# RWKV layer between two halves of a mixture of experts: packed inputs, a written-out order for each engine, and one normalisation moved to ScalarE

## What was changed

- Inputs are packed on the host, so that each partition reads one contiguous stretch: `x` (and the output) by partition, an expert's gate, up and down weights in one row, the shared expert's and router's weights already transposed in one tensor, the RWKV weights and vectors in one tensor. The transposes of weights on TensorE and their copies on ScalarE go. The rows in DRAM for the experts are interleaved by expert, and tokens are numbered so that a partition's 16 rows of the output lie together.
- SyncE waits for the list of left-over blocks first, fetches four of their weights and then the rows; a left-over block takes two transfers where it took three. The experts' output rows are worked out in seven groups rather than two.
- The shared expert's chunks stand among the routing steps in both fronts. The router of a batch waits for the one-hot of the batch before, where it waited for its slots; logits and ranks have banks of their own.
- The lists with lags are replaced by a written order of steps for each engine, with the second front in it.
- The normalised input of the RWKV block (`block_input`) goes from GpSimd's tensor_scalar to ScalarE's activation with scale and bias; the small operations on variances go from GpSimd to VectorE.
- ScalarE runs a one-column Silu at the start.

The diff, cut to its core:

```diff
+    AHEAD = 4
+    REST_GROUPS = ((E, E + 5), (E + 5, E + 10), (E + 10, NBLK))
...
+            sp.dma_start(tiles(X, 0), of_batch(x_in, 0)).then_inc(s_x[0], 16)
+            sp.dma_start(w_shared[:, :], t_in["shared"]).then_inc(s_wsh, 16)
+            for b in range(1, NB):
+                sp.dma_start(tiles(X, b), of_batch(x_in, b)).then_inc(s_x[b], 16)
+            room_dram = xs_dram.rearrange("(r e) w -> r e w", e=E)
...
+            sp.dma_start(room_dram[0:P], x_rows[:, 0:E, :]).then_inc(s_zfill, 16)
...
+                sp.dma_start(experts_e[:, e:e + 4, :], t_in["experts"][e:e + 4].rearrange("e p w -> p e w")
+                             ).then_inc(s_wmoe, 16)
+            y_rows_dram = y_dram[0:CAP].rearrange("(p t) d -> p t d", t=NT)
...
+                sp.wait_ge(s_place, v + 1)
+                _, at = nc.values_load_multi_w_load_instructions(
+                    place[0:1, 0:2 * REST], engines=[mybir.EngineType.SP], min_val=0,
+                    max_val=(CAP - P + 1) * E,
+                    skip_runtime_bounds_check_because="experts and rows as VectorE counted them")
+                def rest_weights(j):
+                    e = nc.s_assert_within(at[j], min_val=0, max_val=E - 1)
+                    sp.dma_start(rest_w[:, j, :], t_in["experts"][bass.ds(e, 1)].rearrange(
+                        "e p w -> p (e w)")).then_inc(s_rest[j], 16)
+                def rest_rows(j):
+                    sp.dma_start(x_rows[:, E + j, :], xs_dram[bass.ds(at[REST + j], P * E), :].rearrange(
+                        "(p e) w -> p e w", e=E)[:, 0, :]).then_inc(s_rest[j], 16)
+                for j in range(AHEAD):
+                    rest_weights(j)
...
+            sp.dma_start(w_att[:, :], t_in["att"]).then_inc(s_watt, 16)
...
-                    g.wait_ge(sa["a_mv"], n)
-                    g.tensor_scalar(a_veps[i][:, 0:J], a_mv[i][:, :, 1], EPS, None, ALU.add)
-                    g.tensor_scalar(a_veps[i][:, J:2 * J], a_mv[i][:, :, 1], 1.0 + EPS, EPS * EPS,
-                                    ALU.mult, ALU.add).then_inc(sa["a_veps"], 1)
                     g.wait_ge(sa["a_veps"], n)
                     if b >= 2:
                         g.wait_ge(sa["a_norm"], b - 1)
-                    g.tensor_tensor(a_rstd[i][:, :], a_veps[i][:, :], half_neg[:, 0:2 * J], ALU.pow
+                    g.tensor_tensor(a_rstd[i][:, J:2 * J], a_veps[i][:, J:2 * J], half_neg[:, 0:J], ALU.pow
                                     ).then_inc(sa["a_rstd"], 1)
+                def rstd_own(b):
+                    i, n = b % 2, b + 1
+                    g.wait_ge(sa["a_veps"], n)
+                    if b >= 2:
+                        g.wait_ge(sa["a_in"], b - 1)
+                    g.tensor_tensor(a_rstd[i][:, 0:J], a_veps[i][:, 0:J], half_neg[:, 0:J], ALU.pow
+                                    ).then_inc(sa["a_own"], 1)
+                    g.wait_ge(sa["a_own"], n)
+                    g.tensor_tensor(a_shift[i][:, :], a_neg[i][:, :], a_rstd[i][:, 0:J], ALU.mult
+                                    ).then_inc(sa["a_shift"], 1)
...
-                pipelined([(two_inputs, 3), (rstd_in, 0), (fall, 1), (change, 3), (block_input, 1),
-                           (old_denominator, 1), (old_numerator, 1), (denominator, 1), (rstd_out, 5),
-                           (rstd_mid, 2), (scatter_out, 7)])
...
+                def block_input(b):
+                    i, n = b % 2, b + 1
+                    a.wait_ge(sa["a_shift"], n)
+                    if b >= 2:
+                        a.wait_ge(sa["x2"], b - 1)
+                    for j in range(J):
+                        m = a.activation(a_in[i][:, j, :], X[:, J * b + j, :], ACT.Identity,
+                                         scale=a_rstd[i][:, j:j + 1], bias=a_shift[i][:, j:j + 1])
+                    m.then_inc(sa["a_in"], 1)
+                turned_in(0)
+                turned_in(1)
+                two_sides(0)
+                exp_new_out(0)
+                exp_now(0)
+                exp_old(0)
+                receptance(0)
+                exp_old_out(0)
+                block_input(0)
...
+                normalize(1, 0)
+                gate(2)
+                turned_mid(3)
+                turned(1, 0)
+                first_relus(3)
+                last_relus(3)
+                scale_rows(1, 0)
+                gate(3)
+                normalize(1, 1)
+                shared_silu(1, 0, 0)
+                turned(1, 1)
+                normalize(1, 2)
+                shared_silu(1, 0, 1)
+                turned(1, 2)
+                normalize(1, 3)
+                scale_rows(1, 1)
+                turned(1, 3)
+                shared_silu(1, 1, 0)
+                scale_rows(1, 2)
+                shared_silu(1, 1, 1)
+                scale_rows(1, 3)
+                shared_silu(1, 2, 0)
+                shared_silu(1, 2, 1)
+                shared_silu(1, 3, 0)
+                shared_silu(1, 3, 1)
...
+            a.activation(th_score[:, 0:1], half_neg[:, 0:1], ACT.Silu)
             normalize(0, 0)
-            a.wait_ge(s_wtp, 1)
-            a.copy(w_routerT[:, :], bank[5][:, 0:E]).then_inc(s_wrt, 1)
-            for b in range(NB):
-                turned(0, b)
-                if b + 1 < NB:
-                    normalize(0, b + 1)
-                if b == 2:
-                    turned_weights()
-                scale_rows(0, b)
-            shared_silus(0)
+            turned(0, 0)
+            normalize(0, 1)
+            normalize(0, 2)
+            shared_silu(0, 0, 0)
+            turned(0, 1)
+            normalize(0, 3)
+            scale_rows(0, 0)
+            turned(0, 2)
+            shared_silu(0, 0, 1)
+            scale_rows(0, 1)
+            shared_silu(0, 1, 0)
+            turned(0, 3)
+            scale_rows(0, 2)
+            shared_silu(0, 1, 1)
+            shared_silu(0, 2, 0)
+            shared_silu(0, 2, 1)
+            scale_rows(0, 3)
+            shared_silu(0, 3, 0)
+            shared_silu(0, 3, 1)
...
+                d.wait_ge(s_mv, n)
+                tiles_b = slice(J * b, J * b + J)
+                d.tensor_scalar(veps[:, tiles_b], mv[:, tiles_b, 1], EPS, None, ALU.add)
+                d.tensor_scalar(neg_mean[:, tiles_b], mv[:, tiles_b, 0], -1.0, None, ALU.mult
+                                ).then_inc(s_veps, 1)
...
+                    for n0, n1 in FIRST_ROWS + REST_GROUPS:
+                        if i == max(n0 - 1, 0):
+                            out_rows(v, n0, n1)
...
+                    d.wait_ge(sa["a_mv"], n)
+                    wait("a_shift", b - 1)
+                    d.tensor_scalar(a_veps[i][:, J:2 * J], a_mv[i][:, :, 1], 1.0 + EPS, EPS * EPS,
+                                    ALU.mult, ALU.add)
+                    d.tensor_scalar(a_veps[i][:, 0:J], a_mv[i][:, :, 1], EPS, None, ALU.add)
+                    d.tensor_scalar(a_neg[i][:, :], a_mv[i][:, :, 0], -1.0, None, ALU.mult
+                                    ).then_inc(sa["a_veps"], 1)
...
-                pipelined([(inputs, 0), (peaks, 1), (numerator, 2), (outputs, 5), (from_out, 1),
-                           (norm_mid, 3), (from_now, 1), (invert, 2), (norm_in, 0), (mix_for_k, 3),
-                           (receive, 2), (new_numerator, 1), (key_value, 1), (norm_out, 5),
-                           (slots_out, 7), (scan_denominator, 1), (scan_numerator, 1),
-                           (mix_for_r, 3), (choose_out, 6), (scale_out, 5), (mid, 2)])
...
+                inputs(0)
+                norm_in(0)
+                inputs(1)
+                inputs(2)
+                norm_in(1)
+                peaks(0)
+                norm_in(2)
+                from_now(0)
+                from_out(0)
+                inputs(3)
+                peaks(1)
...
+                mid(2)
+                outputs(0)
+                norm_mid(2)
+                numerator(3)
+                invert(3)
+                mix_for_k(2)
+                receive(3)
+                norm_ffn(1, 0)
+                mid(3)
+                mix_for_r(2)
+                scale_ffn(1, 0)
+                norm_mid(3)
+                outputs(1)
+                mix_for_k(3)
+                norm_ffn(1, 1)
+                outputs(2)
+                mix_for_r(3)
+                scale_ffn(1, 1)
+                choose(1, 0)
+                norm_ffn(1, 2)
+                scale_ffn(1, 2)
+                outputs(3)
+                act_chunk(1, 0, 0)
+                norm_ffn(1, 3)
+                find_slots(1, 0)
+                choose(1, 1)
+                scale_ffn(1, 3)
+                act_chunk(1, 0, 1)
+                find_slots(1, 1)
+                choose(1, 2)
+                residual(1, 0)
+                find_slots(1, 2)
+                choose(1, 3)
+                act_chunk(1, 1, 0)
+                find_slots(1, 3)
+                act_chunk(1, 1, 1)
+                rests_of_experts(1)
+                experts_of_rests(1)
```

(204 more changed lines are left out.)

469 lines of the change are left out of this document (238 added, 231 removed).

## The program it belongs to

```python
x = x + 0.5 * ffn(layernorm(x))
x = x + attn(layernorm(x))
x = x + 0.5 * ffn(layernorm(x))

def ffn(x):                       # E = 16 experts, H = 128, F = 256, top 1
    logits = x @ w_router.T
    mask = one_hot(top_1(logits)); scores = sigmoid(logits) * mask
    gate, up = split((scores.T[:, :, None] * x) @ gate_up_proj)
    expert_out = (up * silu(gate)) @ down_proj
    shared = silu(x @ w_gate.T) * (x @ w_up.T) @ w_down.T
    return shared + expert_out.sum(axis=0)

def attn(x):                      # per channel, over the 512 tokens of a sequence
    h = layer_norm(x, ln1_g, ln1_b); hx = token_shift(h)
    k, v = mix(h, hx, tm_mix_k) @ wk, mix(h, hx, tm_mix_v) @ wv
    r = sigmoid(mix(h, hx, tm_mix_r) @ wr)
    x = x + (r * wkv_scan(k, v, time_decay, time_first)) @ wo
    h = layer_norm(x, ln2_g, ln2_b); hx = token_shift(h)
    kk = square(relu(mix(h, hx, cm_mix_k) @ cwk))
    return x + sigmoid(mix(h, hx, cm_mix_r) @ cwr) * (kk @ cwv)
```

## Where the time went without the edit

| | us |
|---|---|
| median of 3 executions | 327.9 (327.11 to 328.29) |
| profiled execution, its own time | 328.34 |
| span of the profiled execution | 326.6 |
| TensorE busy (matmul) | 246.9, 76% of the span |
| TensorE weight loads busy | 195.7, 60% |
| VectorE busy | 186.5, 57% |
| ScalarE busy | 123.0, 38% |
| GpSimd busy | 170.7, 52% |

### Profiler output for the unedited kernel

How to read it: one execution, slowest core, us unless ns; L and a number is a source line. 1 busy time by engine, 2 the same in 40 slices (tenths; PEclk the granted TensorE clock), 3 DMA queues, 4 the chain that set the end, 5 groups by cost and what they waited for, 6 DMA issues and landing times.

```text
span 326.6 us, 5069 instructions
## 1 busy us (share of the span) xinstructions
PE 246.9 (76%) x1481; PEld 195.7 (60%) x1481; DVE 186.5 (57%) x538; ACT 123.0 (38%) x293; POOL 170.7 (52%) x218
## 2 busy tenths in 40 slices
PE   4986997999994088175969493969639979999930
PEld 4873565999993033042537372839335559999930
DVE  3653744544443459999999975432637544444413
ACT  2575121444444014324663434073371204444420
POOL 5777300466666248969777634224375004666650
PEclk9998799999999559876988987595957999999985
DMA  7999678882111400000000000000011889911118
GB/s 211 288 365 319 157 212 254 249 268 99 50 40 50 128 0 0 1 1 0 2 0 0 1 2 1 0 0 27 8 51 51 224 244 273 298 61 48 49 41 257
DMA packets 44730, 35.37 MB, mean 108 GB/s; under 512 B 5424, under 2 KB 37184, under 8 KB 44704
## 3 DMA queue, kind: packets, MB, share of 16 engines
q1 hardware_dynamic: 41696, 28.82, 30.8%
q0 software_dynamic: 3008, 6.23, 5.1%
HBM read 26.68 MB, written 8.36 MB: 107 GB/s over the span
## 4 chain that ended last, share of the span: by engine, by line
PE 45%; DVE 21%; issue 11%; SPq 8%; DMA 5%; POOL 4%; ACT 4%; POOLq 0%; DVEq 0%; ACTq 0%
PE bank L1312 13%; PE bank L1321 6%; PE bank L1437 4%; PE bank L1231 4%; PE bank L1273 3%; PE bank L1263 3%; SPq L373 3%; PE bank L1264 3%; DMA y_rows<-y_dram 2%; DVE rest_w L1123 2%; SPq L369 2%; SPq L371 2%; PE bank L1217 2%; DVE xnT L1037 2%; PE bank L1302 2%
## 5 line engine op out<-in xcount | busy, mean ns | idle before, releaser
L460 POOL DMA_INDIRECT y_dram<-y_rows,out_row x62 | 59.3, 957 | 74.5 <-ACT y_rows L647 73.3
L929 DVE TENSOR_TENSOR ma<-mg,bank 128x256 f32<-128x256 f32 x62 | 26.1, 421 | 47.2 <-ACT mg L638 43.1
L638 ACT ACTIVATE mg<-bank 128x256 f32<-128x256 f32 x62 | 23.8, 384 | 53.6 <-PE bank L1312 53.6
L445 POOL DMA_INDIRECT xs_dram<-xs,slot x32 | 31.2, 976 | 18.1 <-issue 8.5
L1312 PE MATMUL bank<-xsT,experts 128*128 128x128 f32 x256 | 33.7, 275 | 0.0
L1312 PE MATMUL bank<-xsT,rest_w 128*128 128x128 f32 x240 | 31.7, 275 | 0.0
L1312 PEld LDWEIGHTS bank<-xsT,experts 128*128 128x128 f32 x256 | 31.2, 192 | 0.0
L1312 PEld LDWEIGHTS bank<-xsT,rest_w 128*128 128x128 f32 x240 | 29.2, 192 | 0.0
L1263 PE MATMUL bank<-xnT,w_gateT 128*128 128x512 f32 x32 | 19.0, 677 | 5.6 <-DVE act L908 5.6
L1273 PEld LDWEIGHTS bank<-w_downT,act 128*128 128x128 f32 x128 | 16.0, 200 | 10.4 <-DVE act L908 9.1
L908 DVE TENSOR_TENSOR act<-sg,bank 128x512 f32<-128x512 f32 x16 | 11.0, 688 | 18.2 <-PE bank L1273 10.9
(11 more groups left out here) (194 smaller groups left out, 546.4 us busy)
## 6 DMA issues: line engine op xcount, KB each, us to landing
rest_w<-_L_ffn_gate_up_proj_dram SPq DMA_DIRECT2D x30, 256.0 KB, 3.0
experts<-_L_ffn_gate_up_proj_dram SPq DMA_DIRECT2D x4, 1024.0 KB, 7.8
rest_w<-in_L_ffn_down_proj_dram SPq DMA_DIRECT2D x30, 128.0 KB, 3.3
experts<-in_L_ffn_down_proj_dram SPq DMA_DIRECT2D x16, 128.0 KB, 6.7
y_rows<-y_dram SPq DMA_DIRECT2D x8, 256.0 KB, 3.5
x_rows<-xs_dram SPq DMA_DIRECT2D x30, 66.0 KB, 2.9
x_rows<-xs_dram SPq DMA_DIRECT2D x4, 330.0 KB, 4.1
xs_dram<-x_rows SPq DMA_DIRECT2D x1, 1056.0 KB, 9.0
```

Of the source, the lines that this page charges most:

```text
L445: g.indirect_dma_start(out=xs_dram, out_offset=bass.IndirectOffsetOnAxis(ap=slot[:, k:k + 1], axis=0), in_=xs[:, k, :], in_offset=None).th ...
L460: g.indirect_dma_start(out=y_dram, out_offset=bass.IndirectOffsetOnAxis(ap=out_row[:, n:n + 1], axis=0), in_=y_rows[:, n % NROW, :], in_of ...
L638: a.activation(mg[n % NMG][:, :], bank[2 + n % NGU][:, 0:F2 // 2], ACT.Silu).then_inc(s_mg, 1)
L929: d.tensor_tensor(ma[n % NMG][:, :, :].rearrange("p c f -> p (c f)"), mg[n % NMG][:, :], bank[2 + n % NGU][:, F2 // 2:F2], ALU.mult).then_ ...
```

## Forecast, written ahead of the run

Limits in turn: TensorE's shared expert behind the first routing, VectorE in the RWKV body, then a chain of batches followed by the shared expert. Savings of 7, 13 and 2 us sum to 22 of 327.9: 306 us, range 293 to 317.

## Measured

Change in run time: -8.8%.

| | before | after |
|---|---|---|
| median | 328.1 us (327.11 to 330.07, 4 runs) | 299.67 us (298.94 to 302.8, 4 runs) |
| ratio to before | | 0.9116, 95% interval 0.9069 to 0.9164 |
| span of the profiled execution | 326.6 us | 297.2 us |
| TensorE / VectorE / ScalarE / GpSimd busy | 246.9 / 186.5 / 123.0 / 170.7 us | 231.5 / 192.6 / 125.9 / 150.6 us |

What follows compares the result with a forecast made beforehand.

Steps and rivals of the forecast that it cites:

- the first front: Routing before the first expert blocks: shared expert moves into TensorE's gaps, blocks start at 47 us, about 7 us saved.
- the expert blocks: The 31 blocks of either half, forecast to stay as they are.
- The RWKV body has little to find: RWKV body: VectorE is the limit, busy 46.42 of 51 us and 32.97 of 35, so a new order finds little.
- the second front and the tail: RWKV tail and second front: shared-expert overlap 12 us, freed lags 3, less about 2 for variance operations: 13 us saved.
- freed lags: RWKV tail and second front: freeing the lags between batches gives 3 us more.
- the overlap: Second front: about half of the 25.5 us from 242.53 to 268 fits idle time of 200 to 242, 12 us.
- The granted clock of 0.71: Behind the RWKV body: stated with VectorE busy 10.07 of 25 us; no saving was assigned to the clock.
- The gathers: Gathers of expert output, 2.52 and 4.07 us, read a partition's rows together: 2 us saved of both.
- The rival of reloaded function tables: ScalarE: alternating Tanh and Silu reload tables, some twelve loads, 15 us; with 10 from order, 330 us; chance of slower 0.04.
- GpSimd is no limit: block_input leaves GpSimd, which was said to be no limit; no saving was assigned to the move.

## Review

### Why the prediction was right in its direction and its range, and where it was wrong

The prediction said 306 us in a range of 293 to 317, from 327.9; the kernel took 299.67 us. The sum was 22 us and the measured gain 28.4. The direction and the main idea, that TensorE waits in the tail and the fronts and a new order fills it, held; the sizes did not, and that the sum came within 7 us is in part luck, since terms that were too small and too large stand against each other. In the profiled executions the spans differ by 29.4 us: 26.7 from the RWKV layer and the second front (forecast 13), 5.0 from the first front (7), and the expert blocks with their gathers took 2.3 longer (forecast 2 shorter).

**The main cause.** The written order of the RWKV layer and the second front, with the shared expert among its routing, saves about 24 us of the 28.4, an estimated 4 to 6 of them by the shared expert (5.8 us in both fronts together, 1.5 of it before the first RWKV input). With only that undone, the old lists with lags back on all engines and all else changed, the kernel took 324.03 us. The largest piece is the RWKV tail, from the last reciprocal to the last residual: 43.8 us before, 43.9 with the lists back, 28.0 after. In the old list TensorE met the turn (transposes) and the router of the second front of an early batch ahead of each of the last two batches' products. It was idle for 3.5 us before its own last transposes, for 1.7 and 2.3 us before the two turns and for 0.7 before each router, and did what came next at a lower granted clock (0.60 and 0.62 in two pieces of 7 to 9 us, that is mostly at 1.2 GHz of the two levels 1.2 and 2.4), so that a group of 32 matmuls took 5.55 and 6.30 us that takes 3.81 and 3.58 us after the change. In the written order TensorE is busy for 26.0 of 28.0 us at full clock. With the old lists and 58 transposes added in TensorE's idle stretches to keep the clock up, the tail fell from 43.9 to 36.6 us and the kernel took 318.44 us: 7.3 us of the tail are the clock. About 8.6 are the order itself, nearly all of it idle time: TensorE had no work of use for 9.0 us of that tail, and for 2.0 in the changed kernel. With the old lists and only the two groups of 32 moved ahead of turns and routers on TensorE, the tail took 39.7 us; the idle time stayed (8.4 to 8.2 us) and the same 181 matmuls took 31.5 us in place of 35.4, at a clock of 0.85. So the idle time went with other parts of the order than this one step. The Trainium skill, "TensorE: Matmul & The Clock Gate", "What's actually happening", says that the array's clock has two levels and follows how busy the array was lately; the traces agree, with 0.75 granted over that tail with gaps and 0.95 with the same gaps filled.

**"The RWKV body has little to find" held roughly:** 77.4 to 73.3 us, 4.2 saved. Before, VectorE was busy for 70.25 of these 77.4 us, so there were 7 us of its idle time to find; 2.7 are left after the change. The prediction's sum gave the body nothing.

**The term that was mis-sized: the second front and the tail.** The prediction gave 12 us to the shared expert in the gaps of the routing, 3 us to freed lags (batches that no longer wait for their turn in the loop), less 2 for VectorE's new small operations, 13 in all. Measured, the stretch from the first RWKV input to the second blocks fell by 26.7 us: 4.2 in the body, 15.8 in the tail, 0.9 in the routing, 5.9 behind it. The tail alone was worth five times the term for the lags, and the overlap half of its own. With the shared expert put back behind the routing in both fronts the kernel took 305.48 us, about 6 us more than changed, and the stretch behind the second routing 27.1 us where it now has 19.9. The granted clock of 0.71 from 200 to 225 us stood in a row that the prediction read, and it was told as a fact and not priced; the clock's share of the tail is 7.3 us. VectorE's busy time from the first RWKV input to the second blocks went from 113.8 to 115.3 us, near the 2 us forecast.

**The first front: right in direction, wrong in what bounds it.** The blocks were forecast to start at 47 us in place of 54, bounded by the list of left-over blocks. Their first transposes started at 49.4 us in place of 54.4, and their first expert matmul at 50.7 in place of 55.7: 5 us saved, 7 forecast. (In five other runs with the same first front that matmul came at 48.5 to 49.5, so part of the missing 2 us may be chance.) The list was ready at 35.92; what ended last was the 16 scatters of tokens on GpSimd, one each 1.26 us from 23.08 on, and 4.84 us for the last to land. The chunks of the shared expert ahead of the ranks had pushed the first scatter from 15.38 to 23.08; with the chunks behind the routing it stood at 16.38. The prediction did not ask what bounds the front once the shared expert is away. The same chain now ends the second front, with the last scatter started at 229.29 and landed at 233.83. And the wait costs twice: TensorE idles for 3.6 us before the first rows of the first front, and its first 11 matmuls of blocks then take 2.0 us at a granted clock of 0.50, where 22 took 2.3 us at 1.00 before. The prediction had the blocks stay as they are.

**The gathers gave nothing.** Forecast 2 us from reading a partition's rows together. They took 3.12 and 3.58 us in the chain, 2.52 and 4.07 before, 6.7 us against 6.6. The larger pieces did not pay elsewhere either: with x, output and experts' weights back in their own tensors the kernel took 297.35 us, with 33,259 packets in place of 17,674, in an interval that overlaps the packed kernel's. The Trainium skill, "DMA: Bandwidth & Descriptors", "Specifications", names 512 B as the smallest transfer for line rate. By that, x in pieces of 512 B was at line rate already; the traces agree as far as longer pieces were no faster: 2.8 us for the first batch's x in 512 B pieces and 3.8 us packed, 4.99 and 5.10 us for the second batch's.

**The rival of reloaded function tables did not come.** The prediction's strongest way to a slower kernel was a table load of 1.28 us on ScalarE at every change between Tanh and Silu. ScalarE loaded 4 tables of 1.28 us before and 3 after. Tanh ran between Silus with no load, so the alternation was free. Before, a load stood ahead of the first Silu of each front and on the chain (at 29.85 and 242.53 us); after, the first front has none there, and the one of the second front (at 203.00) is off the chain.

**`block_input` on GpSimd or ScalarE made little difference.** Put back on GpSimd, the kernel took 302.21 us (300.08 to 304.31) against 299.67 (298.94 to 302.8); the intervals of the ratios overlap. That GpSimd is no limit, as the prediction said, is not contradicted in the RWKV layer, and no longer holds in the fronts.

**Left open.** The last scatter took 4.84 and 4.54 us to land, while four prefetches of 384 KB that SyncE issues ahead of the rows (from 38.80 on in the first front) were under way; scatters on the same queue landed in 2.3 us in the median. Before, with no such prefetch ahead, the rows behind the last scatter of the second front were asked for 2.3 us after it started (250.01 and 252.34). That the prefetches slow it fits this, but was not tried. Nor was it tried which engine's list brings the 8.6 us of order in the tail; moving TensorE's two last groups of products alone ahead of turn and router shortened the tail by 4.2 us and the kernel by 1.1 us, to 322.95, within the uncertainty. Whether packing the shared expert's and the RWKV weights is worth anything was not tried either.

### What to carry to other kernels

Where batches go through in-order engines by lists with lags, read the tail by itself: TensorE's idle stretches there cost their own length, and then the lower clock for what follows, and moving one step on one engine (here 39.7 us of tail in place of 43.9) may shift the low clock to other matmuls and leave the idle time as it was. Price a low granted clock (0.75 over this tail) in any stretch that the change touches, by the same matmuls' time in a stretch at 1.00. And before an overlap is credited with the whole time that it hides, look for what ends second; here it was a chain of 16 scatters.

### What the runs showed of the hardware

Work whose result nobody reads made a kernel faster: 58 transposes, 6.8 us of TensorE's time, took 5.6 us off 324.03, because the clock stayed up for the products behind them. The reverse is in the changed kernel: its expert blocks begin behind an idle stretch of 3.6 us, and their first 11 matmuls took 2.0 us at a granted clock of 0.50.

Longer pieces did not make a transfer faster: 256 KB of x landed in 2.8 us in pieces of 512 B, and in 3.8 to 4.1 us packed in the six runs with x packed, in each of these runs with the shared expert's weights issued right behind it.

Changing between Tanh and Silu cost ScalarE no table load, and the load that did stand ahead of a Silu cost its 1.28 us and nothing more: the step before it ended at 202.99 us, the load ran from 203.00, and the Silu began at 204.30.
